# Attention and expert layer: the opening reordered, with fewer constant products, weights split earlier and chunk 1 of x prepared sooner

## The diff under test

- Step 0 (the projections of chunk 1) now uses the split form too: `split_from` is true from n = 0. Its order on TensorE is: transpose of x first, then the scores, then q ahead of z.
- All five weight splits come earlier. ScalarE makes the hi parts of wq, wk, wkg, wg and wv inside step -1; VectorE makes the lo parts of wq and wk before it, wkg's inside it, wg's behind it and wv's inside step 0.
- Chunk 1 is normalised inside step -1, ahead of `k_endT`.
- `keep_clock` before the first transpose goes from 12 to 4, behind it from 5 to 3, and the 8 between step -1 and step 0 are gone.
- The statistics of x are cut otherwise: chunks (0), (1), (2), (3, 4), (5, 6, 7) in place of (0), (1), (2, 3), (4, 5), (6, 7). The last two parts are taken at the end of VectorE's steps 0 and 1, ahead of `gate_out`, instead of in their middle.
- Expert 0's splits: one in each of steps 2, 3 and 4 instead of before step 2, before step 5 and in step 7. Steps 2 to 4 are written out on ScalarE and VectorE instead of looped.
- Expert 1's load is issued before the last stores of attention instead of after the routing.

```diff
-            return not (isinstance(n, int) and n < 1)
+            return not (isinstance(n, int) and n < 0)
...
-        stat_parts = (slice(0, 1), slice(1, 2), slice(2, 4), slice(4, 6), slice(6, NCH))
+        stat_parts = (slice(0, 1), slice(1, 2), slice(2, 3), slice(3, 5), slice(5, NCH))
...
                 store_rows(n)
+            e.wait_ge(S["wlo_d"], 3)
+            load_expert(1)
...
-            with e.Fori(1, E) as ei:
+            with e.Fori(2, E) as ei:
...
+            def weight_hi(dst, src, ready):
+                e.wait_ge(S[ready], 16 if ready.startswith("w_") else 1)
+                e.activation(flat_of(dst), flat_of(src), ACT.Copy).then_inc(S["weight_hi_d"], 1)
...
                 if not project:
                     gate_logs()
-                    split_hi(0, 0, 2)
...
-                if attend:
+                if attend and not count(n):
                     take_k_end()
+                elif not attend:
+                    weight_hi(wq_hi, wq, "w_q")
+                    weight_hi(wk_hi, wk, "w_k")
                 turn_x()
+                if attend and count(n):
+                    take_k_end()
+                if attend and count(n):
+                    input_scale(2, stat_parts[2])
                 if attend:
                     gate_logs()
+                else:
+                    weight_hi(wkg_hi, wkg, "wkg_d")
+                    weight_hi(wg_hi, wg, "w_g")
                 decay_logs()
+                if not attend:
+                    weight_hi(wv_hi, wv, "wv_d")
...
                     input_scale(*scale)
+                if split:
+                    split_hi(*split)
...
-            act_step(0, True, True, False, scale=(3, stat_parts[3]))
...
-            act_step(1, True, True, True, scale=(4, stat_parts[4]))
-            split_hi(0, 0, 0)
-            with e.Fori(2, NCH - 3) as n:
-                act_step(n, True, True, True)
-            split_hi(0, 0, 1)
+            act_step(0, True, True, False)
+            input_scale(3, stat_parts[3])
+            act_step(1, True, True, True)
+            input_scale(4, stat_parts[4])
+            for m in range(3):
+                act_step(2 + m, True, True, True, split=(0, 0, m))
...
+            def weight_lo(dst, src, hi, nth):
+                e.wait_ge(S["weight_hi_d"], nth)
+                e.tensor_tensor(flat_of(dst), flat_of(src), flat_of(hi).bitcast(F32), ALU.subtract).then_inc(S["weight_lo_d"], 1)
...
+                    if not attend:
+                        weight_lo(wkg_lo, wkg, wkg_hi, 3)
...
+                    if not attend:
+                        e.wait_ge(S["rstd_d"], 2)
+                        e.wait_ge(S["xnT_ps"], 1)
+                        normalise_chunk(0, 1)
+                        normalise_chunk(1, 1)
                     e.wait_ge(S["k_inv_d"], nxt + 1)
...
+                if attend and count(n):
+                    split_x()
                 if attend:
                     update_state()
-                if split_from(n):
+                if split_from(n) and not count(n):
                     split_x()
...
                 sum_decays()
+                if attend and count(n):
+                    weight_lo(wv_lo, wv, wv_hi, 5)
...
                 if attend:
                     widen_state()
+                if last_look:
+                    input_stats(last_look)
+                if split:
+                    split_lo(*split)
...
+            weight_lo(wq_lo, wq, wq_hi, 1)
+            weight_lo(wk_lo, wk, wk_hi, 2)
             e.wait_ge(S["w_b"], 32)
             vec_step(-1, False, True, False, look=stat_parts[1])
-            e.wait_ge(S["rstd_d"], 2)
-            e.wait_ge(S["xnT_ps"], 1)
-            normalise_chunk(0, 1)
-            normalise_chunk(1, 1)
+            weight_lo(wg_lo, wg, wg_hi, 4)
             e.wait_ge(S["x_rest"], 16 * NB)
             input_stats(stat_parts[2])
...
             e.wait_ge(S["rstd_d"], 3)
-            vec_step(0, True, True, False, ahead=True, look=stat_parts[3])
...
-            vec_step(1, True, True, True, ahead=True, look=stat_parts[4])
+            vec_step(0, True, True, False, ahead=True, last_look=stat_parts[3])
+            e.wait_ge(S["rstd_d"], 4)
+            vec_step(1, True, True, True, ahead=True, last_look=stat_parts[4])
             e.wait_ge(S["rstd_d"], 5)
-            split_lo(0, 0, 0)
-            with e.Fori(2, NCH - 3) as n:
-                vec_step(n, True, True, True, ahead=True)
-            split_lo(0, 0, 1)
+            for m in range(3):
+                vec_step(2 + m, True, True, True, ahead=True, split=(0, 0, m))
...
-            keep_clock(12)
+            keep_clock(4)
...
+                if attend and count(n):
+                    turn_x()
                 if attend:
                     e.wait_ge(S["k_endT_d"], two(n))
                     score_pair(0, 0).then_inc(S["scores_half_ps"], 1)
                     turn_k_end()
                     score_pair(0, 1).then_inc(S["scores_ps"], 1)
-                turn_x()
+                if not (attend and count(n)):
+                    turn_x()
...
                 if not attend:
-                    keep_clock(5)
+                    keep_clock(3)
                     e.wait_ge(S["wkg_d"], 1)
+                if attend and count(n):
+                    e.wait_ge(S["xnT_lo_d"], 1)
+                    e.wait_ge(S["weight_lo_d"], 1)
+                    project_q()
                 project_z()
...
             pe_step(-1, False, True, False)
-            keep_clock(8)
+            pe_step(0, True, True, False)
             e.wait_ge(S["w_o"], 16)
             e.wait_ge(S["w_r"], 16)
-            pe_step(0, True, True, False)
             pe_step(1, True, True, True)
```

More of the change, by code:

```diff
@@ L137, in gla_moe_layer @@
             "stats_d mean_var_d log_var_d rstd_d xn_d "
-            "wkg_ps wkg_d head_means_d wv_d wkg_hi_d wkg_lo_d wq_hi_d wq_lo_d wk_hi_d wk_lo_d wg_hi_d wg_lo_d wv_hi_d wv_lo_d "
+            "wkg_ps wkg_d head_means_d wv_d weight_hi_d weight_lo_d "
             "xnT_ps xnT_d xnT_hi_d xnT_lo_d z_ps z_abs_d z_exp_d z_log_d z_low_d decay_sum_d decay_q_d decay_k_d "
@@ L388, in take_x2T, with act_step @@
                 e.activation(x2nT[:].rearrange("p k n -> p (k n)"), pX[:], ACT.Copy).then_inc(S["x2nT_d"], 1)
-            def act_step(n, attend, project, finish, scale=None, route=False):
+            def weight_hi(dst, src, ready):
+                e.wait_ge(S[ready], 16 if ready.startswith("w_") else 1)
+                e.activation(flat_of(dst), flat_of(src), ACT.Copy).then_inc(S["weight_hi_d"], 1)
+            def act_step(n, attend, project, finish, scale=None, route=False, split=None):
                 nxt, prv = n + 1, n - 1
@@ L720, in take_logits, with vec_step @@
                 e.tensor_copy(logits[:, bass.ds(NB * i, NB), :], pLogits).then_inc(S["lg_d"], 1)
-            def vec_step(n, attend, project, finish, ahead=False, route=False, look=None):
+            def weight_lo(dst, src, hi, nth):
+                e.wait_ge(S["weight_hi_d"], nth)
+                e.tensor_tensor(flat_of(dst), flat_of(src), flat_of(hi).bitcast(F32), ALU.subtract).then_inc(S["weight_lo_d"], 1)
+            def vec_step(n, attend, project, finish, ahead=False, route=False, look=None, last_look=None, split=None):
                 nxt, prv = n + 1, n - 1
@@ L756, in split_x @@
                 def split_x():
-                    e.wait_ge(S["xnT_hi_d"], n)
+                    e.wait_ge(S["xnT_hi_d"], n + 1)
                     e.tensor_tensor(flat_of(xnT_lo), pX[:], flat_of(xnT_hi).bitcast(F32), ALU.subtract).then_inc(S["xnT_lo_d"], 1)
@@ L807, in vec_step @@
                     silu()
-                    split_lo(0, 0, 2)
                     route_keep(0)
@@ L867, in _ @@
                             head_means[:].rearrange("p k h -> p (k h)").unsqueeze(2).broadcast_to([P, KD * H, DV]), ALU.subtract).then_inc(S["wv_d"], 1)
+            weight_lo(wq_lo, wq, wq_hi, 1)
+            weight_lo(wk_lo, wk, wk_hi, 2)
             e.wait_ge(S["w_b"], 32)
             vec_step(-1, False, True, False, look=stat_parts[1])
-            e.wait_ge(S["rstd_d"], 2)
-            e.wait_ge(S["xnT_ps"], 1)
-            normalise_chunk(0, 1)
-            normalise_chunk(1, 1)
+            weight_lo(wg_lo, wg, wg_hi, 4)
             e.wait_ge(S["x_rest"], 16 * NB)
             input_stats(stat_parts[2])
[L877 to L882, removed]
             e.wait_ge(S["rstd_d"], 3)
-            vec_step(0, True, True, False, ahead=True, look=stat_parts[3])
-            weight_lo(wg_lo, wg, wg_hi, "wg_hi_d", "wg_lo_d")
-            weight_lo(wv_lo, wv, wv_hi, "wv_hi_d", "wv_lo_d")
-            vec_step(1, True, True, True, ahead=True, look=stat_parts[4])
+            vec_step(0, True, True, False, ahead=True, last_look=stat_parts[3])
+            e.wait_ge(S["rstd_d"], 4)
+            vec_step(1, True, True, True, ahead=True, last_look=stat_parts[4])
             e.wait_ge(S["rstd_d"], 5)
```

(19 more changed lines are left out.)

## The program it belongs to

```python
x = x + attn(layernorm(x))
x = x + ffn(layernorm(x))

def attn(x):                       # 8 heads, dk 16, dv 32, chunks of 128
    q = x @ Wq; k = x @ Wk * scaling
    gk = log_sigmoid(x @ Wkg1 @ Wkg2 + bkg2) / 16
    v = x @ Wv; g = x @ Wg + bg
    # per chunk: S = exp(gk_sum) * S + k^T v ;  o = q S + tril(q k^T) v
    o = chunked_gla(q, k, v, gk)
    o = (o - mean(o)) / sqrt(var(o) + 1e-5)
    return (silu(g) * o) @ Wo

def ffn(x):                        # 8 experts, inner width 512
    w = top_p(softmax(x @ router_w.T), 0.9)
    return sum(((silu(x @ gate_w[e].T) * (x @ up_w[e].T)) @ down_w[e].T) * w[:, e:e+1]
               for e in range(8))
```

## The kernel as it stood

| what | before |
|---|---|
| median of 3 runs | 422.28 us (421.12 to 423.79) |
| the profiled execution | 421.31 us |
| its span | 419.5 us |
| TensorE busy (PE) | 388.3 us, 93% |
| VectorE busy (DVE) | 272.0 us, 65% |
| ScalarE busy (ACT) | 206.5 us, 49% |
| GpSimd busy (POOL) | 151.4 us, 36% |
| mean granted TensorE clock | 0.975 |

### Its profile

One profiled execution on the slowest core, in us unless ns is written; L12 is line 12 of the kernel. 1 busy time (PEld: TensorE's weight loads), 2 busy tenths in 40 slices (PEclk: granted clock), 3 DMA queues, 4 the chain that ended last, 5 costly groups with the idle time before them and its releaser, 6 DMA issues.

```text
span 419.5 us, 9301 instructions
## 1 busy us (share of the span) xinstructions
PE 388.3 (93%) x3293; PEld 352.1 (84%) x3294; DVE 272.0 (65%) x605; ACT 206.5 (49%) x436; POOL 151.4 (36%) x137
## 2 busy tenths in 40 slices
PE   6999999999997785999999999999999999999970
PEld 6866687787785584999999999999999999999960
DVE  3597796697787774576674675774674674574430
ACT  1567657658665520353644644633644644633330
POOL 4000000000004003245565565565565564765553
PEclk9999999999999989799999999999999999999995
DMA  6700010110110215118337245274137345333331
GB/s 188 280 1 23 29 52 10 42 50 1 50 51 0 77 31 177 53 33 211 54 54 218 55 100 153 46 206 68 30 51 214 54 103 156 49 62 58 53 64 29
DMA packets 29196, 33.92 MB, mean 81 GB/s; under 512 B 5926, under 2 KB 23280, under 8 KB 29168
## 3 DMA queue, kind: packets, MB, share of 16 engines
q0 software_dynamic: 9888, 13.39, 18.4%
q1 hardware_dynamic: 17296, 19.08, 13.4%
q10 hardware_dynamic: 1984, 1.08, 0.9%
HBM read 23.33 MB, written 10.95 MB: 82 GB/s over the span
## 4 chain that ended last, share of the span: by engine, by line
PE 81%; DVE 7%; issue 3%; ACT 3%; DMA 2%; POOL 1%; POOLq 1%; DVEq 0%; ACTq 0%
PE pS L1321 7%; PE pS L1322 6%; PE pS L1323 6%; PE pVY L1356 5%; PE pQG L1321 5%; PE pVY L1357 5%; PE pVY L1358 5%; PE pQG L1322 5%; PE pQG L1323 5%; PE pVY L1052 4%; PE pS L1103 4%; PE pX L1343 2%; PE pS L1064 2%; PE pQG L1052 2%; PE pX L1206 2%
## 5 line engine op out<-in xcount | busy, mean ns | idle before, releaser
L326 POOL DMA_INDIRECT out_dram<-ybuf,idx_s x50 | 84.2, 1684 | 62.6 <-ACT ybuf L563 50.5
L314 POOL DMA_INDIRECT xg<-token_rows,idx_g x56 | 58.1, 1038 | 72.9 <-issue 35.9
L1321 PE MATMUL pS<-xhi,whi 128*128 128x256 f32 x200 | 60.0, 300 | 2.4 <-DVE xlo L969 2.4
L1356 PE MATMUL pVY<-whi,hhi 128*128 128x256 f32 x200 | 59.1, 296 | 0.6 <-DVE hlo L994 0.6
L1322 PE MATMUL pS<-xlo,whi 128*128 128x256 f32 x200 | 57.3, 287 | 0.0
L1323 PE MATMUL pS<-xhi,wlo 128*128 128x256 f32 x200 | 57.2, 286 | 0.0
L1357 PE MATMUL pVY<-wlo,hhi 128*128 128x256 f32 x200 | 56.4, 282 | 0.0
L1321 PE MATMUL pQG<-xhi,whi 128*128 128x256 f32 x200 | 56.4, 282 | 0.0
L1322 PE MATMUL pQG<-xlo,whi 128*128 128x256 f32 x200 | 56.3, 282 | 0.0
L1358 PE MATMUL pVY<-whi,hlo 128*128 128x256 f32 x200 | 56.3, 282 | 0.0
L1323 PE MATMUL pQG<-xhi,wlo 128*128 128x256 f32 x200 | 56.1, 280 | 0.0
(11 more groups left out here) (227 smaller groups left out, 876.6 us busy)
## 6 DMA issues: line engine op xcount, KB each, us to landing
raw<-in_L_ffn_gate_w_dram SPq DMA_DIRECT2D x8, 512.0 KB
raw<-in_L_ffn_up_w_dram SPq DMA_DIRECT2D x8, 512.0 KB
raw<-in_L_ffn_down_w_dram SPq DMA_DIRECT2D x8, 512.0 KB
out_dram<-x SPq DMA_DIRECT2D x7, 256.0 KB, 2.1
token_rows<-x2n SPq DMA_DIRECT2D x7, 256.0 KB, 2.2
xs<-in_L_attn_x_dram SPq DMA_DIRECT2D x2, 768.0 KB, 7.4
xg<-token_rows,idx_g POOLq DMA_INDIRECT x56, 2.9
out_dram<-ybuf,idx_s POOLq DMA_INDIRECT x50, 3.8
```

Source lines behind the costliest of these rows:

```text
L314: e.indirect_dma_start(out=xg[:, u, :], out_offset=None, in_=rows[:, :], in_offset=bass.IndirectOffsetOnAxis(ap=idx_g[:, u:u + 1], axis=0) ...
L326: e.indirect_dma_start(out=sums[:, :], out_offset=bass.IndirectOffsetOnAxis(ap=idx_s[:, u:u + 1], axis=0), in_=ybuf[:, u * D:(u + 1) * D], ...
L1321: e.matmul(out_c, whi[q][:, w], xhi[:, x], start=(k == 0), stop=False)
L1356: e.matmul(y, hhi[h][:, x], whi[q][:, w], start=opens, stop=False, skip_group_check=True)
```

## Forecast, written ahead of the run

TensorE's order of work, with VectorE and ScalarE handing it operands, was taken to set the end of the first stages. Gains of 4.6 + 1.1 + 1.3 + 0.5 = 7.5 us gave 414.8 us, range 411.5 to 419.5.

## On the chip

New time over old: 0.9835, so faster.

| what | before | after |
|---|---|---|
| median | 421.93 us (421.12 to 423.79, 4 runs) | 415.04 us (414.82 to 415.95, 4 runs) |
| the profiled execution | 421.31 us | 415.95 us |
| its span | 419.5 us | 414.2 us |

The ratio after to before is 0.9835, with a 95% interval of 0.9808 to 0.9861: 6.9 us or 1.6% faster.

The account below looks back on a forecast made before the run.

Parts of the forecast that it names:

- four terms: Opening through step 1: earlier start 4.6, wg and wv splits 1.1, statistics 1.3, split products 0.5; sum 7.5 us.
- The earlier start: Opening: with fewer fillers, step 0's projections, which began at 23.21, start some 4.6 us earlier.
- 3.0 us gained: Before the first transpose: 4 fillers instead of 12 let it start near 7.5, gaining 3.0 us.
- 0.3 by the second: Behind the first transpose: five fillers cut to three gain 0.3 us.
- 1.78 less 0.5: Before step 0: dropped fillers gain 1.78 us; 0.5 given back for chunk 1's split and the wait for chunk 2's scale.
- The statistics out of the middle: VectorE's steps: statistics (1.31) leave the middle of its work for its end, gaining 1.3 us.
- The weight splits out of the gap between the steps: Around step 1: ScalarE's splits of wg and wv (0.62 and 0.52, on the chain) move into earlier slack, gaining 1.1 us.
- Split products in step 0: Step 0: seven sets at 0.78 instead of 1.10 save 2.2 us of TensorE; 0.5 counted, as VectorE then binds.
- The experts' part: Steps 2 to 4: expert splits should lie in slack; expert 1's earlier load is worth about nothing.
- The danger named: Opening: chunk 2 lands late, VectorE waits, TensorE without fillers gets a lower clock, eating the whole gain: 421 us.
- the three later terms: Wg and wv splits around step 1 (1.1), statistics (1.3) and step 0's split products (0.5 us).

## Review

### Why the prediction was right, and where single steps missed

The prediction was 414.8 us by four terms; the kernel took 415.04, against 421.93 before. The main cause of the gain is that TensorE begins the first two steps' work earlier and is kept supplied there: in the profiled run it leads by 3.9 us at the end of step 0 and by 5.7 us at the end of step 1, and all that follows keeps this lead but for 0.4 us. Two parts carry it. With the constant products (the fillers) put back into the new kernel it took 419.6 us, 4.55 more; with the statistics put back into the middle of the steps it took 419.4 us, 4.4 more, of which 2.5 are in the lead at the end of step 1, 1.0 came in the routing, under a granted clock of 0.50, and 0.9 is what the profiled run of the new kernel lies above its median. These figures overlap (they add up to more than 6.9), so they are no shares. The cut of the fillers and the reordering need each other: the reordering without the cut gained 2.4 us, the cut without the reordering lost 3.0 us between the medians (1.5 by the ratio), and both together gained 6.9.

- **The earlier start, forecast at 4.6 us: too large.** The projections of step 0 started at 20.05 instead of 23.21 us, 3.16 earlier; in a kernel that differs from the new one only in the experts' splits and expert 1's load they started at 19.12, 4.09 earlier. The step that failed is the first: "3.0 us gained" by the shorter block of fillers, and 0.3 by the second, took the products behind them at the speed they had before. TensorE starts at half rate, and fewer fillers did not bring the full rate sooner (about 9.4 us before). So with the cut the transposes and the last fillers ran in the slow stretch. The four products of z (the projection for the decays) ended at 10.68 us in that other kernel, 2.2 earlier than the 12.89 before, not 3.3. In the profiled run of the new kernel the half rate lasted until about 11.4 us, and z ended at 11.68, only 1.2 earlier. Three other kernels with the same opening on TensorE had the full rate by about 9.6 us, so this further 1.0 us belongs to the run and not to the change. It also fits why the profiled run was 0.9 us above the others, which were not profiled. From the end of z to step 0's projections 1.9 us was gained, where 1.78 less 0.5 was counted; the wait for chunk 2's scale and chunk 1's lo part was there, with TensorE idle for 0.63 us.
- **The statistics out of the middle, forecast at 1.3 us: too small.** Undone alone they cost 2.49 us by the end of step 1, 1.35 in step 0 and 1.14 in step 1. The forecast counted one of the two steps.
- **The weight splits out of the gap between the steps, forecast at 1.1 us: not measured by itself.** Their early place matters in another way than forecast: with the fillers alone cut from the old kernel, three weight splits stood in front of `k_end` (the scaled keys that TensorE waits for), and TensorE went idle.
- **Split products in step 0, forecast at 0.5 us: about that, as far as the runs tell.** With step 0 alone in full float32 the new kernel took 416.21 us, 1.2 more, but the intervals overlap; by the traces 0.35 us was lost by the end of step 1.
- **The experts' part, forecast at nothing: held.** With all of it put back the median was 415.05 us. Two of its six runs took about 417.8, which stays open.
- **The danger named, a clock that falls when TensorE lacks its fillers, is real, but not for this change.** In the old kernel with only the fillers cut, six of ten runs took 424.9 us or more (median 424.9, 3 us slower than with the fillers): in the profiled one TensorE was idle for 1.83 us, and its granted clock was 0.50 from about 19.6 to 29.9 us. With 8 fillers in that gap the clock stayed at 1.00 and the kernel took 420.1 us. In the new kernel the clock read 1.00 from 12 to 45 us; the same stretch (18 to 20 us) has TensorE busy for 1.42 us where the cut alone left 0.17. So with the reordering the cut brought no fall of the clock in the profiled run.

The forecast gain was 7.5 us and the measured one 6.9, and that the forecast time came within 0.3 us is in part luck. The 7.5 were taken off 422.28 us, where the old kernel's median is now 421.93; and terms that were too large and too small made up for one another. In the profiled run the lead was 3.16 us at the start of step 0's projections (forecast 4.6) and grew by 2.56 us to 5.72 until the end of step 1, where the three later terms had 2.9 together: their sum was nearly right, but the statistics made most of it and not, as far as the runs tell, the splits of wg and wv. The profiled run lacks the 0.9 us that it was above the median of its kernel: in the kernel with the experts' part put back, whose opening reached the full rate early, the lead was 4.09 and then 6.65 us, nearly the whole gain.

The Trainium skill ("TensorE: Matmul & The Clock Gate", Part 1, What's actually happening) says that an idle TensorE drops to 1.2 GHz and that sustained work brings back 2.4 GHz. The trace agrees: 0.50 after the idle 1.83 us, 1.00 when the same gap was filled. One fall without such a gap is told at the end.

### What to carry to other kernels

Filler products are not to be judged by the time they take: look at what TensorE would wait for once they are gone. Cutting them pays most when the operands they hide are made earlier in the same change, and a gap that remains is better filled than left empty: in the old kernel the cut lost 3.0 us with the gap empty and gained 1.4 us with it filled. Work that only a later step needs, such as statistics of later chunks, belongs behind the last operand that TensorE waits for in this step; 1.8 us of VectorE in the middle of a step cost 1.35 us of the whole.

### What the runs showed of the hardware that was not expected

- The moment at which TensorE reaches its full rate at the start differs from run to run of the same opening. By their timelines the four products of z took 1.81, 1.72 and 1.31 us in three kernels and 1.03, 1.10 and 1.10 us in three others, all with 4 and 3 fillers and TensorE busy from 3.15 us on. The granted clock of these stretches reads 1.00 all the while, so here the length of the products tells the rate, and the clock column does not. The Trainium skill ("TensorE: Matmul & The Clock Gate", Part 1, What's actually happening) says that the transition point varies by 500 ns either way. The traces agree that it varies, but by about 2 us (from about 9.2 to 11.4 us), and the measurement decides.
- A short idle time can be dear: after 1.83 us without work TensorE ran at half rate for about 10 us. The same kernel's ten runs fell into two groups about 3 us apart. Only one of them was profiled; the mean granted clock of the faster four was 0.965 to 0.968, still below the 0.974 to 0.983 of the old kernel, so a shorter fall is likely there, but this was not shown.
- The clock also fell without such a gap: in the new kernel with the experts' part put back, TensorE was busy for 3.97 us of the stretch from 42 to 46 us and idle for 0.15 us at 46.6, and the granted clock was 0.50 from 47 to 50 us. What brings this fall was not found.
